# Far taps of a grouped convolution as half-height quadrant products, interleaved between two batch rows

### What is the reference?

```python
def _L1_cond_ref(x, c, weight, c_weight, bias):      # _L2_cond_ref is the same
    N, C_IN, L = (32, 64, 1024)
    C_OUT, K, GROUPS = (64, 9, 4)
    C_DIM, PAD, STRIDE = (128, 4, 1)
    out = lax.conv_general_dilated(x, weight, window_strides=(STRIDE,), padding=[(PAD, PAD)],
                                   dimension_numbers=('NCH', 'OIH', 'NCH'), feature_group_count=GROUPS)
    ctx = jnp.einsum('nd,od->no', c, c_weight)
    out = out + ctx[:, :, None] + bias[None, :, None]
    return out
...
    x = x + _L0_ffn_ref(_L0_cond_ref(x, ...), ...)
    x = x + _L1_ffn_ref(_L1_cond_ref(x, ...), ...)
    x = x + _L2_ffn_ref(_L2_cond_ref(x, ...), ...)
    x = x + _L3_ffn_ref(_L3_cond_ref(x, ...), ...)
```

### What does the change do?

In both layers, for three of the four groups, each far product is replaced by its two quadrants: 64 partitions deep and 64 output columns wide. A tile's convolution is now split into part 0 and part 1 instead of by batch row. Part 0 has the near products of groups 0 to 2 for both batch rows, and then the lower quadrants of row 0 alternating with the upper ones of row 1. Part 1 has the near and the whole far products of group 3, and then the other quadrants, behind a wait for the last of part 0 (`crossed`). Both banks are now complete only at the end of part 1: both evictions stand behind it, and part 0 of the next tile waits for both.

```diff
@@ -383,14 +383,28 @@
             dve.wait_ge(edges, 2 * len(K["Xs"]))
 
 
-def conv_windows(pe, out, taps, x, xs, b):
-
-    rows = out.rearrange("k (p c) -> k p c", p=KC)
-    for g in range(GROUPS):
-        cols = rows[:, :, g * GI:(g + 1) * GI]
-        pe.matmul(cols, x[:, b * GROUPS + g, :], taps[0][:, g, :], start=True, stop=False)
-        last = pe.matmul(cols, xs[:, b * GROUPS + g, :], taps[1][:, g, :], start=False, stop=True)
-    return last
+def conv_part(pe, banks, taps, x, xs, t, part, crossed, done):
+
+    rows = [bank[:].rearrange("k (p c) -> k p c", p=KC) for bank in banks]
+    whole = GROUPS - 1
+    for b in range(2):
+        for g in ((whole,) if part else range(whole)):
+            cols = rows[b][:, :, g * GI:(g + 1) * GI]
+            pe.matmul(cols, x[:, b * GROUPS + g, :], taps[0][:, g, :], start=g == 0, stop=False)
+            if part:
+                pe.matmul(cols, xs[:, b * GROUPS + g, :], taps[1][:, g, :], start=False, stop=False)
+    lower, upper = (slice(0, CH), slice(PAD, KC), slice(CH, P)), (slice(CH, P), slice(0, PAD), slice(0, CH))
+    if part:
+        pe.wait_ge(crossed, t + 1)
+    for g in range(whole):
+        for b in range(2):
+            rung, phases, cols = upper if b != part else lower
+            last = pe.matmul(rows[b][:, phases, g * GI:(g + 1) * GI], xs[rung, b * GROUPS + g, :], taps[1][rung, g, cols],
+                             start=False, stop=bool(part) and g == whole - 1)
+            if part and g == whole - 1:
+                last.then_inc(done, 1)
+    if not part:
+        last.then_inc(crossed, 1)
 
 
 def load_windows(sp, dram, t, dst, sem):
@@ -429,9 +443,9 @@
         pv = s_.banks("pv", 2)
         x1_stored, X_loaded = s_.slot_sems("x1_stored", 4), s_.slot_sems("X_loaded", 3)
         (xT_mm, xT_made, h_mm, hp_made, m_mm, route, wh_made, wh_turned, whT_made, o_mm, x1_made, Xs_made, conv_done,
-         y_made, topped) = s_.sems(
+         y_made, topped, crossed) = s_.sems(
             "xT_mm xT_made h_mm hp_made m_mm route_step wh_made wh_turned whT_made o_mm x1_made Xs_made conv_done "
-            "y1_made y1_topped")
+            "y1_made y1_topped conv_crossed")
         RS = 6
         LAG = 4
         fc1T = A["fc1T"].rearrange("(l p) h -> p l h", p=P)
@@ -495,8 +509,6 @@
 
             for s in range(NT + LAG):
                 t = s - LAG
-                if t >= 0:
-                    conv_out(t, 0)
                 if s < NT:
                     at = RS * s
                     dve.wait_ge(m_mm, s + 1)
@@ -520,6 +532,7 @@
                     dve.wait_ge(wh_made, s + 1)
                     dve.sem_inc(route, 1)
                 if t >= 0:
+                    conv_out(t, 0)
                     conv_out(t, 1)
                     dve.wait_ge(y_made, 2 * (t + 1))
                     dve.tensor_reduce(K["top"][:, t, :].unsqueeze(2), K["y1T"][:, t, :, :], AX.X, ALU.max,
@@ -536,13 +549,13 @@
         def _(pe):
             pe.wait_ge(K["taps_loaded"], 16 * 4)
 
-            def conv(t, b):
-                if b == 0:
+            def conv(t, part):
+                if part == 0:
                     pe.wait_ge(X_loaded[t % 3], 16 * KC * (t // 3 + 1))
                     pe.wait_ge(Xs_made, 2 * (t + 1))
-                if t >= 1:
-                    pe.wait_ge(y_made, 2 * (t - 1) + b + 1)
-                conv_windows(pe, pv[b][:], K["taps"][0], X[t % 3], Xs[t % 3], b).then_inc(conv_done, 1)
+                    if t >= 1:
+                        pe.wait_ge(y_made, 2 * t)
+                conv_part(pe, pv, K["taps"][0], X[t % 3], Xs[t % 3], t, part, crossed, conv_done)
 
             for s in range(-1, NT + LAG):
                 if 0 <= s < NT:
@@ -665,9 +678,9 @@
     x1_loaded, x2_stored, y2_stored = [s_.slot_sems(n) for n in ("l1_x1_loaded", "x2_stored", "y2_stored")]
     X_loaded = s_.slot_sems("X2_loaded", 3)
     (bias_loaded, base_loaded, kept, mag_made, peaked, turned, quoted, spread, scaled, rounded, z_hi, z_lo, f_mm, xb, x2_part, x2_made,
-     Xs_made, conv_done, y2_made, base_rounded, base_rest, g_mm, g_out) = s_.sems(
+     Xs_made, conv_done, y2_made, base_rounded, base_rest, g_mm, g_out, crossed) = s_.sems(
         "l1_bias_loaded base_loaded cols_kept row_mag_made row_peaked row_turned row_quoted row_spread y_scaled y_rounded z_hi z_lo f_mm "
-        "xb_made x2_part x2_made Xs2_made conv2_done y2_made base_rounded base_rest latent_mm latent_out")
+        "xb_made x2_part x2_made Xs2_made conv2_done y2_made base_rounded base_rest latent_mm latent_out conv2_crossed")
     LATENT = [6, 7, 0, 1, 2, 3, 4, 5]
     QS = 1 + 1 + QUOTS + 1
     LAG = 3
@@ -685,13 +698,13 @@
             act.wait_ge(conv_done, 2 * (t - 2))
         shift_windows(act, Xs[t % 3], X[t % 3], Xs_made)
 
-    def conv_half(pe, t, b):
-        if b == 0:
+    def conv_half(pe, t, part):
+        if part == 0:
             pe.wait_ge(X_loaded[t % 3], 16 * KC * (t // 3 + 1))
             pe.wait_ge(Xs_made, 2 * (t + 1))
-        if t >= 1:
-            pe.wait_ge(y2_made, 2 * (t - 1) + b + 1)
-        conv_windows(pe, pv[b][:], K["taps"][1], X[t % 3], Xs[t % 3], b).then_inc(conv_done, 1)
+            if t >= 1:
+                pe.wait_ge(y2_made, 2 * t)
+        conv_part(pe, pv, K["taps"][1], X[t % 3], Xs[t % 3], t, part, crossed, conv_done)
 
     def conv(pe, t):
         conv_half(pe, t, 0)
@@ -935,8 +948,6 @@
                     round_(g, 0, KC)
             if s < NT:
                 add(s, 0)
-            if s >= LAG:
-                conv_out_half(dve, s - LAG, 0)
             if g:
                 if n == 2 and j == 0:
                     quotients(g)
@@ -955,7 +966,7 @@
             if s < NT:
                 add(s, 1)
             if s >= LAG:
-                conv_out_half(dve, s - LAG, 1)
+                conv_out(dve, s - LAG)
         conv_out(dve, NT - 3)
 
     def tensor(pe):
```

### What does the profiler show before the change?

One profiled execution on the slowest core, in us unless ns is written; L12 is line 12 of the kernel. 1 busy time (PEld: TensorE's weight loads), 2 busy tenths in 40 slices (PEclk: granted clock), 3 DMA queues, 4 the chain that ended last, 5 costly groups with the idle time before them and its releaser, 6 DMA issues.

```text
span 1741.3 us, 20651 instructions
## 1 busy us (share of the span) xinstructions
PE 1610.1 (92%) x7768; PEld 1300.5 (75%) x7768; DVE 830.0 (48%) x1307; ACT 506.7 (29%) x761; POOL 327.4 (19%) x266
## 2 busy tenths in 40 slices
PE   6799778999999879999999999999599999999993
PEld 3688635888987547887888888887468888888873
DVE  5355437898456455853333333332823333333344
ACT  2343213333327441202222222212232222222121
POOL 2000011123407451011111111113521111111111
PEclk9899879999999999999999999999899999999997
DMA  8477663465675675883211111116821111111146
GB/s 285 113 173 170 169 105 97 133 201 183 207 262 162 218 261 203 317 298 130 85 49 49 48 48 48 49 49 180 227 77 49 49 49 48 48 48 49 49 121 181
DMA packets 113113, 230.18 MB, mean 132 GB/s; under 512 B 22439, under 2 KB 61471, under 8 KB 111650
## 3 DMA queue, kind: packets, MB, share of 16 engines
q1 hardware_dynamic: 81322, 154.19, 28.1%
q0 software_dynamic: 18880, 59.85, 11.7%
q10 hardware_dynamic: 12832, 15.08, 3.0%
HBM read 160.31 MB, written 76.61 MB: 136 GB/s over the span
## 4 chain that ended last, share of the span: by engine, by line
PE 74%; DMA 7%; DVE 3%; issue 1%; ACT 1%; POOL 0%; ACTq 0%; DVEq 0%; POOLq 0%
PE pu L1845 25%; PE pd L1845 22%; PE l_po L1845 10%; PE pf L1845 6%; DMA l_x3b<-in_L_ffn_ln_beta 3%; DMA l_x3b<-scratch_x3b 2%; PE pw L392 2%; PE pw L391 2%; PE l_ea L1221 2%; PE l_ea L1778 1%; DMA scratch_expert_out<-expert_out,pair_ids 1%; DMA scratch_g<-latent_out 1%; PE l_po L1778 1%; PE pg L998 1%; PE l_ea L1793 1%
## 5 line engine op out<-in xcount | busy, mean ns | idle before, releaser
L1845 PE MATMUL pd<-down_hi,hid_hi 128*128 128x512 f32 x640 | 250.7, 392 | 10.4 <-DVE acc L2091 7.5
L1845 PE MATMUL pd<-down_hi,hid_lo 128*128 128x512 f32 x640 | 250.0, 391 | 0.0
L1845 PE MATMUL pd<-down_lo,hid_hi 128*128 128x512 f32 x640 | 249.9, 391 | 0.0
L1845 PE MATMUL pu<-y_hi,up_hi 128*128 128x512 f32 x640 | 249.2, 389 | 0.0
L1845 PE MATMUL pu<-y_hi,up_lo 128*128 128x512 f32 x640 | 249.0, 389 | 0.0
L1845 PE MATMUL pu<-y_lo,up_hi 128*128 128x512 f32 x640 | 249.0, 389 | 0.0
L2156 DVE TENSOR_TENSOR hid_lo<-hidden,hid_hi 128x512 fp32r<-128x512 f32 x64 | 44.3, 692 | 396.7 <-ACT hid_hi L2064 396.7
L1987 POOL TENSOR_TENSOR down_lo<-raw,down_hi 128x1024 fp32r<-128x1024 f32 x40 | 100.4, 2509 | 699.7 <-ACT down_hi L2000 699.7
L2058 ACT ACTIVATE hidden<-pu 128x512 f32<-128x512 f32 x64 | 38.3, 598 | 465.0 <-PE pu L1845 465.0
L2095 DVE TENSOR_TENSOR acc<-pd,acc 128x512 f32<-128x512 f32 x224 | 143.5, 686 | 54.7 <-PE pd L1845 51.4
L1845 PEld LDWEIGHTS pd<-down_hi,hid_hi 128*128 128x128 f32 x640 | 120.7, 189 | 37.4 <-DVE acc L2091 8.8
(11 more groups left out here) (314 smaller groups left out, 2564.1 us busy)
## 6 DMA issues: line engine op xcount, KB each, us to landing
X<-scratch_x SPq DMA_DIRECT2D x256, 64.0 KB, 2.7
l_x<-scratch_x SPq DMA_DIRECT2D x32, 512.0 KB, 6.5
delta<-scratch_expert_out SPq DMA_DIRECT2D x32, 512.0 KB, 6.3
raw<-in_up SPq DMA_DIRECT2D x32, 512.0 KB, 3.7
raw<-in_down SPq DMA_DIRECT2D x32, 512.0 KB, 4.3
x_in<-in_x SPq DMA_DIRECT2D x16, 512.0 KB, 4.9
scratch_x<-x_in SPq DMA_DIRECT2D x16, 512.0 KB, 4.8
scratch_x<-l_x SPq DMA_DIRECT2D x16, 512.0 KB, 5.4
```

The lines of the kernel that those rows point to most:

```text
L1845: mm = pe.matmul(out, lhs[a], rhs[b], start=first and n == 0, stop=last and n == len(pairs) - 1)
```

### What were the times without the change?

| | us |
|---|---|
| time, median of 3 runs | 1732.76 (1729.97 to 1732.8) |
| the profiled execution's own time | 1743.05 |
| its span in the profile | 1741.3 |
| TensorE busy in the span | 1610.1 (92%) |
| TensorE weight loads busy | 1300.5 (75%) |
| VectorE busy | 830.0 (48%) |
| mean granted TensorE clock | 0.967 |

### Faster or slower?

New time over old: 1.0099, so slower.

| | before | after |
|---|---|---|
| time, median, us | 1731.37 (1728.92 to 1732.8, 4 runs) | 1748.86 (1742.71 to 1750.97, 4 runs) |
| ratio | | 1.0099, 95% interval 1.0076 to 1.0122 |
| span of the profiled execution, us | 1741.3 | 1741.0 |
| TensorE busy, us (records) | 1610.1 (7768) | 1620.2 (8152) |
| mean granted clock | 0.967 | 0.974 |

The kernel is 17.5 us slower. The two profiled spans are alike, as each is of an execution away from its kernel's median (1743.05 us before, 1742.71 after), and that of before had the lower mean clock: 0.007 of 1741 us is 12 us of full-speed cycles.

What follows compares the result with a forecast made beforehand. TensorE was taken to bound the second stretch (busy 184.5 of 186 us), less so the first (126.5 of 145). Overlap and change losses of 0.4 us a tile, 13 us in all, gave 1745 us, range 1714 to 1777.

Steps and rivals of the forecast that it cites:

- The floor of a record: Both convolutions: loading 128 weight columns sets 109 ns a record; if each of 24 new records pays it, 1.28 us more.
- The overlap of the halves: Quadrant pairs in both convolutions: row halves overlap, not fully, with some loss at whole/half changes; 0.4 us a tile.
- Where it lands: Both convolution stretches: 0.4 us charged on each tile, 13 us in all.
- The term: Both convolutions: 0.4 us a tile for incomplete overlap and changes between whole and half products, 13 us in all.
- The later evictions: Between tiles: two evictions of 0.69 us, due before the next tile's first part, are hidden behind a 3.64 us product.
- The way to the other side: Quadrant pairs run at once, costing only 64 moved columns: 0.66 us saved a tile, 1712 us; chance of faster 0.27.

### Why the direction and the size were nearly right, and one step was not

The forecast was 1745 us in a range of 1714 to 1777; measured were 1748.86. The main cause of the 17.5 us is the change between products that use all 128 rows of the array and quadrant products that use 64. A burst is a run of quadrant products with whole ones ahead of it and behind it; the changed kernel has two a tile. A step is the work between two groups of the router's products, one a tile; in the second stretch, where layer 2's convolution runs, it took 12.71 us with whole far products in the new order, 13.39 with the quadrants in two bursts and 14.75 with the same quadrants in six. That is 0.34 us a burst both times. The kernel with six bursts took 1784.67 us, that with none 1732.58, and that of before, run beside them, 1731.0.

- **The floor of a record.** The forecast took 109 ns a record as set by the load of 128 weight columns, so that a quadrant of half the depth and half the width could gain nothing. The floor held: pairs of records come every 112 ns, as whole records do, and with only 32 of the 64 columns computed they still do. Six pairs cost what six whole records cost. That it is the load which sets it, and not another fixed cost of a record, was not tried by itself.
- **The overlap of the halves, the step that failed.** It said that the halves would overlap but not fully, and put 0.4 us a tile on that and on the changes of height together, an amount that no row of before stood behind. The overlap is full: the two records of a pair start 6 to 7 ns apart. The loss is at the changes, 93 ns on entry, 48 in the first pair and 147 to 199 on leaving (as against the same records behind a whole one), in all 0.34 us for most bursts and 0.68 for most tiles. The Trainium skill, page TensorEngine Tiling (Array Packing), section Key Properties, says that changing the tiling mode drains TensorE while its tiles operate independently; the trace agrees in so far as it has 205 ns in place of 112 at the change and 6 ns between the halves; the draining itself is not seen in it. The forecast could have had the size from the trace of before, where a 33-row product stands between whole ones (timeline):

```profile
566.83 0.39 PE L1845 MATMUL l_po<-l_base_lo,l_y2s_hi 128*128 128x512 f32 x1
567.06 0.39 PE L1845 MATMUL l_po<-l_base_hi,l_y2s_lo 128*128 128x512 f32 x1
567.37 0.73 PE L1736 MATMUL l_po<-l_bias,ones_r 33*128 33x512 f32 x2
568.04 0.50 PE L1845 MATMUL l_po<-l_base_hi,l_y2s_hi 128*128 128x512 f32 x1
568.38 0.39 PE L1845 MATMUL l_po<-l_base_lo,l_y2s_hi 128*128 128x512 f32 x1
```

Whole ones start 0.23 us apart. The four starts behind that at 567.06, up to 568.38, took 1.32 us in place of 0.91, so this visit to 33 rows cost 0.41 us, near the 0.34 of a burst. The first of the two 33-row records started 0.31 behind the last whole one, and the first whole one behind them held the next back by 0.34. I had read only that row's load time.

- **Where it lands.** The forecast charged all 32 tiles alike. The second stretch, where TensorE is busy 99% of the time, pays in all but one of its steps (0.64 to 0.68 us each against the order alone): with only its convolution changed the kernel lost 12.5 us (7.8 to 17.4). In the first, where layer 1's convolution runs, TensorE waited 0.2 to 1.0 us a step for a copy by ScalarE in the profiled execution of before, and the longer work filled most such time: eight steps took 71.97 us with quadrants and 70.89 with whole far products in the same order, 0.14 us a step. The term was too small by 0.28 us a tile and was charged in full to 16 tiles that mostly did not pay it. These two errors partly cancel, so it is in part luck that 13 us was forecast and 17.5 measured.
- **The later evictions.** The two evictions of a tile, now behind both parts, were said to be hidden behind products of 3.64 us. With the order and its waits alone the kernel took 1732.58 us, ratio to before 1.0011 (0.9992 to 1.003), and a step of the second stretch 0.06 us more. It held there. At the end of the first stretch, where layer 0 has no work left to put between, TensorE does wait for them in the profile after, 2.9 us in two waits; what they cost was not separated.
- **The way to the other side.** The forecast gave 1712 us for the case that pairs cost only their moved columns. They do not; leaving half the columns out saved 0.02 us a burst.

### What carries over to other kernels?

Zero blocks in a product are worth cutting only where the cut shortens what sets a record's time; here that was not the moved columns, and 64-deep, 64-wide pairs of fp32 records took the 112 ns of one whole record. A visit to part-height products and back cost 0.34 us in this kernel; look for one in the trace before adding 64 of them. Where an engine has waits in a stage, extra work there is cheaper than the same work in a stage that it fills.

### What did the runs show of the hardware that was not expected?

- Two 64-row products on different row halves start 6 to 7 ns apart, weight loads too. The Trainium skill, page TensorE: Matmul & The Clock Gate, section Measured speedup vs the span model, gives about 4 ns per tile for this; the trace, with 6 to 7, is near that.
- Without alternation the overlap is lost only in part: with three products of one half and then three of the other, a second series of records began 278 ns after the first (160 + 112 + 6), while records of the first were still to come, and a burst took 1.09 us in place of 0.81. That the second series is the second half is read from the pattern of starts.
- The price of a burst does not depend on its length: 4 or 12 records, 0.34 us.
